# A fused attention and expert kernel: down weights loaded earlier, gating and bias products regrouped, expert inputs scaled by ScalarE

### What is the reference?

```python
# layer 0: attention
q, k, v = silu(conv4(x @ W + b))            # per projection, q and k normalised per head
alpha, beta = sigmoid(x @ Wa + ba), sigmoid(x @ Wb + bb)
for t in range(S):                          # state S per batch and head, 8 x 8
    Sst = a_t * Sst + b_t * (v_t - a_t * (Sst @ k_t)) k_t^T
    o_t = Sst @ q_t
y = group_norm(o over tokens and head width) * gn_scale + gn_bias
x = x + layernorm(silu(x @ Wg + bg) * y @ Wo + bo)
# layer 1: experts
n = rmsnorm(layernorm(x)); top 2 of softmax(n @ router^T), weights normalised
moe = sum over the 2 experts e of w_e * ((silu(n @ gate_e) * (n @ up_e)) @ down_e)
x = x + layernorm(layernorm(x) + clip(residual_alpha) * moe)
```

### Which lines change?

SyncE issues the three loads of the down weights before the loop of output stores, once the router columns are ready (`xr_ready`), and ScalarE's sums of them begin at chunk 14 instead of 13. The bias products of the last two banks move from the middle of the output product to either side of the group norm's small product, and the zeroing products wait for the first half of the new rows only. Three of GpSimd's eight tiles of affine step and gating go to VectorE. GpSimd works out a shift and ScalarE scales the expert inputs. SyncE issues all four `y_in` loads in order, and two instead of three warming products stand before the last stage. The loads of the two masks are counted on `w_in`.

```diff
...
 THIRDS = [(h, b0, b1) for h in range(NH) for b0, b1 in ((0, 3), (3, 6), (6, 8))]
 WO_BANK = (3, 4, 2, 7, 5, 6)
 
-WARM = 3
-SUM_AT = 13
+WARM = 2
+SUM_AT = 14
+POOL_TILES = 5
 RG = 8
 RY = 4
 PAIRS = [(1, 2), (3, 5), (7, 8), (9, 10), (11, 12)]
...
                     sp.dma_start(raw[:, h, w, :, :], qkv_d[h, w].rearrange("b (h d) t -> (b h) d t", h=H)
                                  ).then_inc(raw_in[h, w], 16)
 
+            sp.wait_ge(xr_ready, T)
+            for q, (h0, m) in enumerate(HC):
+                sp.dma_start(down_w[0:m, :, q, :], down_t[:, h0:h0 + m, :].rearrange("e p n -> p e n")).then_inc(down_in, 16)
+
             def back(n):
                 sp.wait_ge(og_out[n], 16)
                 sp.dma_start(gT[:, n], o_d[n].rearrange("b p t -> p b t")).then_inc(gT_in[n * NH // NB], 16)
...
                 sp.dma_start(o_d[n].rearrange("b (h d) t -> (b h) d t", h=H), og[:, n]).then_inc(og_out[n], 16)
                 if 2 <= n < NB - 1:
                     back(n - 2)
-                if n == 0:
-                    sp.wait_ge(xr_ready, T)
-                    for q, (h0, m) in enumerate(HC):
-                        sp.dma_start(down_w[0:m, :, q, :], down_t[:, h0:h0 + m, :].rearrange("e p n -> p e n")).then_inc(down_in, 16)
             back(NB - 1)
             sp.dma_start(gu_w, gu_t).then_inc(gu_in, 16)
 
...
 
             for k in range(RY):
                 sp.wait_ge(y_out[k], 16 * ((NT + RY - 1 - k) // RY))
-            for g in range(0, G, 2):
+            for g in range(G):
                 sp.dma_start(y_in[g], y_v[:, g * TG:(g + 1) * TG]).then_inc(y_back[g], 16)
 
             for g in range(G):
...
             act.wait_ge(ss_f_ready, T)
             nc.scalar.activation(std_h[:, :], ss_f[:, :], ACT.Sqrt, scale=1.0 / P, bias=eps[:, 0:1]).then_inc(std_h_ready, 1)
 
+            for h in range(NH):
+                act.wait_ge(factor_ready, h + 1)
+                for b in range(B):
+                    i = b * NH + h
+                    nc.scalar.activation(nm[:, i, :], x_all[:, i, :], ACT.Identity, scale=factor[:, i:i + 1],
+                                         bias=nm_shift[:, i:i + 1]).then_inc(nm_ready, 1)
+
             act.wait_ge(tables_ready, 3)
             act.wait_ge(one_tile_ready, 1)
             for k in range(2):
...
             gate(NT - 1, 0)
 
             nc.scalar.activation(gn_s[:, 7:8], all_ones[:, 0:1], ACT.Sqrt)
-            for k in range(RY):
-                act.wait_ge(y_out[k], 16 * ((NT + RY - 1 - k) // RY))
-            for g in range(1, G, 2):
-                act.dma_start(y_in[g], y_v[:, g * TG:(g + 1) * TG]).then_inc(y_back[g], 16)
             act.wait_ge(ss_f_ready, T)
             for g in range(G):
                 tl = slice(g * TG, (g + 1) * TG)
...
             pool.wait_ge(gT_in[1], NB // NH * 16)
             pool.wait_ge(gn_steps, 5)
             affine = own.n
-            for b in range(B + 1):
-                if b < B:
+            for b in range(POOL_TILES + 1):
+                if b < POOL_TILES:
                     own.step(gp.tensor_scalar(yT[:, b, SH:S].rearrange("p (n t) -> p n t", t=DB), gT[:, NB // NH:NB, b, :],
                                               gn_ab[:, 0, b:b + 1], gn_ab[:, 1, b:b + 1], ALU.mult, ALU.add))
                 if b:
...
                 own.link(gp.tensor_scalar(f, halves_of(ss_f)[:, h], (1.0 + RMS_EPS) / P, LN_EPS * RMS_EPS + LN_EPS,
                                           ALU.mult, ALU.add))
                 own.link(gp.tensor_tensor(f, f, mhalf[:, :], ALU.pow))
-                for b in range(B):
-                    i = b * NH + h
-                    gp.tensor_scalar(nm[:, i, :], x_all[:, i, :], x_neg[:, i:i + 1], factor[:, i:i + 1],
-                                     ALU.add, ALU.mult).then_inc(nm_ready, 1)
+                gp.tensor_tensor(halves_of(nm_shift)[:, h], halves_of(x_neg)[:, h], f, ALU.mult).then_inc(factor_ready, 1)
 
             pool.wait_ge(tables_ready, 3)
             pool.wait_ge(one_tile_ready, 1)
...
             dve.wait_ge(gn_rstd, 1)
             own.link(v.reciprocal(gn_s[:, 4:5], gn_s[:, 6:7]))
             own.link(v.scalar_tensor_tensor(gn_s[:, 5:6], gn_s[:, 0:1], -1.0, gn_s[:, 4:5], ALU.mult, ALU.mult))
-            dve.wait_ge(row_in, 2 * 16)
             dve.wait_ge(w_in, N_W * 16)
             for k in range(2):
                 v.tensor_scalar(gn_rhs[:, k, :], b_mask[:, :], gn_s[:, 4 + k:5 + k], None, ALU.mult).then_inc(gn_steps, 1)
...
             for b in range(B):
                 dve.wait_ge(y_aff, b + 1)
                 v.tensor_tensor(yT[:, b, 0:SH], yT[:, b, 0:SH], gateT[:, b, 0:SH], ALU.mult).then_inc(y_ready, 1)
+            dve.wait_ge(gT_in[1], NB // NH * 16)
+            for b in range(POOL_TILES, B):
+                own.step(v.tensor_scalar(yT[:, b, SH:S].rearrange("p (n t) -> p n t", t=DB), gT[:, NB // NH:NB, b, :],
+                                         gn_ab[:, 0, b:b + 1], gn_ab[:, 1, b:b + 1], ALU.mult, ALU.add))
+            own.wait()
+            for b in range(POOL_TILES, B):
+                v.tensor_tensor(yT[:, b, SH:S], yT[:, b, SH:S], gateT[:, b, SH:S], ALU.mult).then_inc(y_ready, 1)
 
             dve.wait_ge(xr_ready, T)
             for q, (h, b0, b1) in enumerate(THIRDS):
...
                 mm(output_rows(NB - 1, a), ident[:, :], slot_rows(slots, a, first_row(a)),
                    start=False, stop=(k == len(PAIRS) - 1)).then_inc(slots_used, 1)
 
-            pe.wait_ge(row_in, 2 * 16)
             for q, block in ((2, 4), (3, 5)):
                 pe.wait_ge(og_sum, block + 1)
                 pe.wait_ge(og_sq, block + 1)
                 output_bias(q)
+            pe.wait_ge(u_kept, NC - 2)
+            pe.wait_ge(state_kept, NC - 1)
+            output_bias(4)
 
             pe.wait_ge(gn_steps, 3)
             pe.wait_ge(og_sq, NB - 1)
             mm(banks[:, 0, 0:2 * B], h_mask[:, :], gn_rhs[:, :, :].rearrange("p k b -> p (k b)"),
                start=True, stop=True).then_inc(gn_psum, 1)
+            output_bias(5)
 
             pe.wait_ge(aq_moved, 2 * NH)
-            pe.wait_ge(u_kept, NC - 2)
-            pe.wait_ge(state_kept, NC - 1)
             for q, (h, b0, b1) in enumerate(THIRDS):
-                if q == 2:
-                    output_bias(4)
-                    output_bias(5)
                 for b in range(b0, b1):
-                    pe.wait_ge(y_pool if h else y_ready, b + 1)
+                    if h and b < POOL_TILES:
+                        pe.wait_ge(y_pool, b + 1)
+                    else:
+                        pe.wait_ge(y_ready, (b - POOL_TILES + B if h else b) + 1)
                     ins = mm(wo_tile(q, b), yT[:, b, h * SH:(h + 1) * SH], w_o_ext[:, :], start=False, stop=(b == b1 - 1))
                 ins.then_inc(wo_psum, 1)
 
-            pe.wait_ge(x_new, T)
+            pe.wait_ge(x_new, B)
             for k in range(2):
                 for bank in (1 + k, 3 + k):
                     mm(banks[:, bank, 0:3 * P], zeros[:, :], ident[:, 0:1].broadcast_to([P, 3 * P]), start=True, stop=True)
```

More of the change, by code:

```diff
@@ L242, in build @@
         ss_f = sb("ss_f", [P, T])
+        nm_shift = sb("nm_shift", [P, T])
         std_h = sb("std_h", [P, T])
@@ L348, in build @@
         w_conv, w_bias = sem("w_conv"), sem("w_bias")
-        w_early, w_in, row_in = sem("w_early"), sem("w_in"), sem("row_in")
+        w_early, w_in = sem("w_early"), sem("w_in")
         gu_in, down_in = sem("gu_in"), sem("down_in")
@@ L389, in build @@
         col_ready, h_ready = sem("col_ready"), sem("h_ready")
+        factor_ready = sem("factor_ready")
         exp_in, exp_done = sem("exp_in"), sem("exp_done")
@@ L406, in build @@
         block = ctx.enter_context(nc.Block())
-        N_CONV, N_BIAS, N_EARLY, N_W = 4, 9, 3, 7
+        N_CONV, N_BIAS, N_EARLY, N_W = 4, 9, 3, 9
         y_v = y_d[0:2 * B * S, :].rearrange("(i p k) f -> p i k f", p=P, k=2)
@@ L434, in _ @@
             sp.dma_start(alpha_sb[:, :], res_alpha.partition_broadcast(P)).then_inc(w_in, 16)
-            sp.dma_start(h_mask[:, :], head_mask).then_inc(row_in, 16)
-            sp.dma_start(b_mask[:, :], batch_mask).then_inc(row_in, 16)
+            sp.dma_start(h_mask[:, :], head_mask).then_inc(w_in, 16)
+            sp.dma_start(b_mask[:, :], batch_mask).then_inc(w_in, 16)
             for g, w in CONVOLVED:
```

### Where does the old version spend its time?

How to read it: one execution, slowest core, us unless ns; L and a number is a source line. 1 busy time by engine, 2 the same in 40 slices (tenths; PEclk the granted TensorE clock), 3 DMA queues, 4 the chain that set the end, 5 groups by cost and what they waited for, 6 DMA issues and landing times.

```text
span 349.9 us, 5520 instructions
## 1 busy us (share of the span) xinstructions
PE 288.6 (82%) x1446; PEld 204.5 (58%) x1446; DVE 255.6 (73%) x703; ACT 189.1 (54%) x546; POOL 240.1 (69%) x349
## 2 busy tenths in 40 slices
PE   6999999598899399987897666239899999998883
PEld 4444435335634275555675452229899988887653
DVE  4747999999999991999999557847866544455205
ACT  2378977803533232665653666437677766565324
POOL 2434298794999999997684447856777777777600
PEclk9999999889879589988888766559999999999998
DMA  7335434300000016000114731311111111212183
GB/s 210 71 114 164 123 105 145 111 2 0 0 1 0 0 32 152 16 22 9 32 30 90 231 131 36 86 30 45 55 52 53 50 50 52 52 52 53 45 242 121
DMA packets 34695, 25.07 MB, mean 72 GB/s; under 512 B 12880, under 2 KB 32336, under 8 KB 34544
## 3 DMA queue, kind: packets, MB, share of 16 engines
q1 hardware_dynamic: 29376, 18.12, 18.3%
q0 software_dynamic: 2592, 5.38, 5.6%
q10 hardware_dynamic: 2704, 1.32, 1.5%
HBM read 15.70 MB, written 9.11 MB: 71 GB/s over the span
## 4 chain that ended last, share of the span: by engine, by line
PE 21%; POOL 21%; DVE 16%; issue 9%; DMA 5%; ACT 2%; SPq 0%; POOLq 0%; DVEq 0%; ACTq 0%
POOL expert_rows L998 7%; PE banks L1609 6%; POOL us L990 6%; DVE banks L1201 4%; DVE banks L1183 4%; PE banks L1542 3%; PE banks L1619 3%; POOL us L871 3%; DMA front<-n_L_ffn_down_weight_dram 2%; POOL slots_buf L869 2%; PE banks L1661 2%; PE banks L1569 2%; DVE ring L1169 2%; DVE outer L1192 2%; POOL slots_buf L907 2%
## 5 line engine op out<-in xcount | busy, mean ns | idle before, releaser
L1542 PE MATMUL banks<-slots_buf,ident 128*128 128x256 f32 (+3 forms) x236 | 59.7, 409 | 15.3 <-POOL slots_buf L108 15.3
L1542 PEld LDWEIGHTS banks<-slots_buf,ident 128*128 128x128 f32 x236 | 43.0, 217 | 32.9 <-POOL slots_buf L108 12.6
L1609 PE MATMUL banks<-states 128*128 128x128 f32 (+1 forms) x468 | 60.6, 280 | 0.0
L1609 PEld LDWEIGHTS banks<-states 128*128 128x128 f32 (+1 forms) x468 | 55.4, 186 | 0.6 <-DVE slots_buf L1352 0.2
L990 POOL DMA_INDIRECT us<-expert_inputs,src x39 | 37.8, 970 | 14.8 <-issue 11.0
L998 POOL DMA_INDIRECT expert_rows<-wx,dest x39 | 38.5, 986 | 12.7 <-issue 11.3
L1472 PE MATMUL banks<-front 128*128 128x512 f32 x96 | 42.8, 595 | 0.7 <-ACT front L544 0.7
L1352 DVE TENSOR_TENSOR slots_buf<-slots_buf,banks 128x384 f32<-128x384 f32 x39 | 21.6, 553 | 29.7 <-ACT slots_buf L756 29.7
L108 POOL TENSOR_TENSOR slots_buf<-states,qn 128x256 f32<-128x256 f32 x59 | 37.6, 676 | 7.9 <-ACT states L673 5.2
L1435 PE MATMUL banks<-slots_buf,ident 128*128 128x448 f32 (+1 forms) x64 | 33.9, 704 | 4.4 <-ACT rn L509 3.4
L756 ACT ACTIVATE slots_buf<-banks 128x384 f32<-128x384 f32 x39 | 19.2, 491 | 32.2 <-PE banks L1609 32.2
(11 more groups left out here) (255 smaller groups left out, 571.9 us busy)
## 6 DMA issues: line engine op xcount, KB each, us to landing
qkv_scratch<-qs SPq DMA_DIRECT2D x12, 256.0 KB, 2.3
raw<-qkv_scratch SPq DMA_DIRECT2D x6, 512.0 KB, 3.3
raw<-_ffn_gate_up_weight_dram SPq DMA_DIRECT2D x1, 2816.0 KB, 10.0
x_all<-in_L_attn_x_dram SPq DMA_DIRECT2D x4, 256.0 KB, 4.8
o_scratch<-qs SPq DMA_DIRECT2D x8, 128.0 KB, 1.8
front<-n_L_ffn_down_weight_dram SPq DMA_DIRECT2D x2, 512.0 KB, 6.0
slots_buf<-o_scratch SPq DMA_DIRECT2D x8, 128.0 KB, 2.6
expert_inputs<-qs SPq DMA_DIRECT2D x4, 256.0 KB, 2.3
```

The lines of the kernel that those rows point to most:

```text
L1542: mm(output_rows(n, s), ident[:, :], slot_rows(slots, s, first_row(s)), start=(s == 0), stop=(not last_block and s == SLOTS - 1)).then_inc ...
L1609: ins = mm(banks[0:m, bank, q * P:(q + 1) * P], gu_cur[:, k, at + h0:at + h0 + m], rhs, start=True, stop=True)
```

### What were the times without the change?

| what | value |
|---|---|
| median of 3 executions | 353.25 us |
| profiled execution, its own time | 351.92 us |
| its span in the trace | 349.9 us |
| busy: TensorE / VectorE / ScalarE / GpSimd | 288.6 / 255.6 / 189.1 / 240.1 us |
| one indirect gather / one scatter, 39 of each, GpSimd busy | 970 / 986 ns |
| issue to landing of the four `y_in` loads | 5.0, 5.6, 7.8, 8.0 us |
| scaling of 8 tiles of `nm` on GpSimd, for each half | 3.46, 3.47 us |

### What was expected?

The prediction took four stretches of the path to the end as touched, with the expert loop, GpSimd's issue of 78 indirect transfers, shifting whole. 7.0 + 2.3 + 1.3 + 2.2 = 12.8 us, so 340.4 us, range 337.8 to 344.5.

### What happened to the run time?

Change in run time: -3.2%.

The kernel after takes 339.75 us (median of 4 executions, 338.36 to 340.95) against 352.53 us before (4 executions, 348.26 to 354.71; the fourth, of 348.26 us, moves the median down from the 353.25 us of the first three). The ratio of the times is 0.9675, with a 95% interval of 0.9576 to 0.9774. The profiled execution after took 339.78 us.

The account below looks back on a forecast made before the run.

Parts of the forecast that it names:

- the main cause: Scan: issuing the down-weights load at chunk 8 removes VectorE's whole 7.0 us stall; GpSimd takes nothing back.
- Gating and output product: Output product: bias products moved around the group norm's small product fill time in which TensorE waits; gain 2.3 us.
- the companion: Gating: three of GpSimd's eight tiles go to VectorE so that TensorE is not held instead; within the 2.3 us.
- Routing: Routing: zeroing products hold rank products some 0.7 us; scaling on ScalarE frees GpSimd's table product, 0.6 us; together 1.3 us.
- The end: Last stage: four row loads in order on one queue, first landing near 3 us, last near 8 us; gain 2.2 us.

### Why the prediction held, and where its steps missed

The forecast was 340.4 us, in a range of 337.8 to 344.5; the kernel takes 339.75 us. The direction and the main cause were right; three of the smaller steps were not.

**The main cause: the scan no longer waits for the down weights.** The forecast said that ScalarE stands 8.64 us at its first sum of the down weights because their load is issued late, that VectorE stands 7.00 us behind it, that an earlier issue removes all of it, and that GpSimd's products would take nothing back. All of that is shown. With the early load as the only edit to the kernel before, VectorE's idle time is gone, the scan takes 82.99 instead of 90.06 us, and the kernel takes 344.48 us against 353.38 us beside it (ratio 0.974, 0.9671 to 0.9808). With the late load as the only edit to the kernel after, ScalarE waits 5.92 us, VectorE 3.63 us, and the kernel takes 344.77 instead of 339.75 us. So the load gives 7.07 us of the 12.71 that the four parts told here add up to (the span is 12.0 us shorter, as this execution came 0.59 us late to the scan and the expert loop took 0.11 us more). The later start of the sums, at chunk 14, adds nothing once the load is early: with either start the scan takes 82.99 us. With a late load it shortens VectorE's wait from 7.00 to 3.63 us.

**Gating and output product: 2.9 us, forecast 2.3.** The bias products stood 2.56 us in the chain between the halves of the output product. The forecast moved them into time in which TensorE waits, counted a little less than that, and took it as needed that three of GpSimd's eight tiles of affine step and gating go to VectorE. The size was a little low, and the companion was wrong. With the bias products alone put back, the last new row comes 14.48 us after the group norm's small product instead of 11.77. So their place is 2.71 of the 2.86 us. It cost that much also because TensorE's clock was low there: the pair took 2.63 us at a granted clock of 0.50, and a pair of the same widths, earlier in the same kernel, 1.41 us at 1.00. With eight tiles on GpSimd and the bias products in their new place it comes 11.79 us after it: nothing lost, in one execution. TensorE takes 1.0 us longer for the output product there, but with five tiles VectorE sets the end, because its own three tiles delay the first new row by 0.61 us. Moving them moved the limit and not the end.

**Routing: 1.73 us, forecast 1.3.** The forecast had two terms. The first was that the zeroing products, by which TensorE clears its banks, started only after the last new row and held up the products of the ranks; started earlier they would give some 0.7 us. The time from that row to VectorE's scan of the counts falls from 5.12 to 4.35 us, 0.77 us. No run put this edit back alone, and these products also ran at a lower clock before (4.50 us at 0.63, now 2.86 us at 1.00), so how much is the order and how much the clock stays open. The second was that GpSimd's scaling of the expert inputs makes its table product late: 0.6 us. In the two traces the time from VectorE's row masks to the first gather falls from 7.98 to 7.54 us, 0.44 us. What the forecast missed is 0.52 us between the two: before, three short VectorE steps on 128x8 numbers took 0.25, 0.40 and 0.39 us, after, 0.17, 0.17 and 0.18. They had run beside GpSimd's scaling. With only that scaling put back on GpSimd the first gather comes 1.32 us later after the last new row. Six short steps take 0.28 to 0.43 us there and the stretch up to the masks grows by 1.25 us, while GpSimd's table product is not late. So the run shows that the scaling's place costs time, and it shows the missed term; that the 0.44 us came by the late table product is read from the kernel before alone. The Trainium skill says in "SBUF — State Buffer", section "SBUF: two separate sides", that one pair of ports is shared by VectorE and GpSimd under an exclusive lock, which whichever starts first holds for its whole instruction, and that ScalarE waits for nobody. On VectorE's side it names instructions in a mode that takes both port pairs, and those with two inputs in SBUF against a GpSimd instruction that reads SBUF. The slowed steps beside GpSimd and their 0.17 us beside ScalarE's scaling agree with it; not every step recorded beside the scaling was slowed, though (the list at the end has them).

**The end: 1.05 us, forecast 2.2.** The step that failed is the guess that the first of four 512 KB loads would land near 3 us once the four stood in order on one queue. It lands in 3.96 us. Issued alone, with the other three held back until it had landed, it takes 3.80 us, so the others hold it by some 0.16 us, and 3.8 us is what such a load takes. The forecast's own terms do not give its size either: a fall from 5.00 to 3 us is 2.0 us, and 2.2 were counted. The 5.00 us before came with two queues, which had issued a load each at 331.85 and 331.86 us and a second each by 332.34. Every kernel profiled with two queues shows 4.81 or 5.00 us, every one with all four on one queue 3.92 to 3.99; no run went back to two queues with nothing else changed. The Trainium skill states in "DMA: Bandwidth & Descriptors", section "Queues, rings and completion order", that each DMA engine takes packets in turn from the queues that have work; the 1.04 us between two queues and one agree. After the first landing there was nothing more to gain: TensorE's sums take 7.40 us in both kernels, and the last group lands in time for them. No run took back the third warming product or the counting of the mask loads; in the trace neither stands on the path, but that was not tried.

**The sum.** 7.0, 2.3, 1.3 and 2.2 us were forecast and 7.07, 2.86, 1.73 and 1.05 us measured. The last term was 1.15 us too high and the two middle ones together 0.99 us too low, so the total came out better than its parts. That the medians fell by 12.78 us where 12.8 were forecast is luck: errors that cancel, with executions of the kernel before over 6 us apart.

### What carries over to other kernels?

Side work that an engine does between the steps of a serial chain needs its data long before the step, not merely before its own use: the queue's order of issue, not the load's length, decided here. From the first issue to the landing that ScalarE waited for the load took 9.04 us before, and it hid whole in the scan once it was issued 13 us sooner. Look in the chain for products that depend on nothing late and stand between two that do; moved to where their engine waits they are free: here the small product comes 10.34 us after the scan's last copy with them around it, and came 10.35 us after it without. When work is moved to relieve one engine, count what it adds on the engine that closes the stage: the end moves only if that one has room.

### What did the runs show of the hardware?

- Small VectorE steps from SBUF to SBUF can take more than twice as long beside GpSimd elementwise work: 0.39 to 0.43 us instead of 0.17 to 0.19. One of GpSimd's tiles takes 0.43 us (eight in 3.44). It isn't certain in every overlap: in the kernel before, four such steps from 219.75 us on, beside the second scaling recorded from 219.63 us, kept their 0.18 or 0.19 us, and so did two, at 215.75 (0.17 us) and 216.28 us (0.19 us), beside the first, recorded from 214.13 to 217.59 us. What tells these apart stays open.
- A load of 512 KB out of DRAM by SyncE's queue landed in 3.80 us alone, in 3.92 to 3.99 us (five kernels) with three more behind it on its queue, and in 4.81 and 5.00 us (two kernels) with one of the three behind it and two on ScalarE's queue, the first issued at the same time.
- A delay can cost more than its length through TensorE's clock: with the load put back, the products of the last block ran at a granted clock of 0.50 (1.2 GHz) from 186.60 to 190.90 us, where the kernel after had 1.00 (2.4 GHz) for them, and the stretch from the scan's end to the small product took 11.90 instead of 10.34 us. Before that stretch TensorE had been idle for 2.94 us; in the kernel before, after the same idle time, it was 0.58 at first (185.60 to 189.70 us) and back at 1.00 for the last of these products (189.70 to 192.50 us). What decides between the two stays open.
- The same products have two prices. In the kernel before a pair of bias products, 408 and 272 columns wide, took 1.41 us at a granted clock of 1.00 (192.38 us) and the next such pair 2.63 us at 0.50 (200.24 us). The zeroing products took 4.50 us at 0.63 before and 2.86 us at 1.00 after.
